# Scattered rows that carry their token and first expert; results side by side; block table earlier in the last chunk

**Profiler page.** The page is one execution under the profiler, slowest core; times in us unless marked ns, Lnnn a source line. Parts: engine busy times, 40 slices in busy tenths (PEclk is TensorE's granted clock), DMA queues, the critical chain, the costliest instruction groups (busy, mean ns, idle before and its releaser), DMA issues.

```text
span 1760.4 us, 34192 instructions
## 1 busy us (share of the span) xinstructions
PE 1454.1 (83%) x9656; PEld 1297.4 (74%) x9657; DVE 1280.4 (73%) x3315; ACT 921.4 (52%) x1435; POOL 846.0 (48%) x1056
## 2 busy tenths in 40 slices
PE   1899999989899994788888878999999899998900
PEld 0677777779898994777877757777777799898800
DVE  4788888766665665888999767878887666665557
ACT  3334444326565652888887863334434276655550
POOL 1454444434455553566666554544444345555520
PEclk9999999999999996899999989999999999999955
DMA  8411111134444443211111101111111345444379
GB/s 282 143 53 50 49 49 49 49 124 135 135 133 133 145 149 119 65 49 48 48 48 48 36 1 50 51 49 49 50 49 49 124 135 148 140 138 133 116 255 347
DMA packets 123829, 176.98 MB, mean 101 GB/s; under 512 B 12976, under 2 KB 105144, under 8 KB 123448
## 3 DMA queue, kind: packets, MB, share of 16 engines
q1 hardware_dynamic: 89384, 95.80, 19.1%
q0 software_dynamic: 25920, 71.86, 11.0%
q10 hardware_dynamic: 8448, 8.39, 1.4%
HBM read 95.78 MB, written 86.70 MB: 104 GB/s over the span
## 4 chain that ended last, share of the span: by engine, by line
PE 39%; issue 20%; DVE 13%; POOL 12%; DMA 7%; ACT 5%; SPq 1%; DVEq 1%; POOLq 1%; another core or an unknown queue 1%; ACTq 0%
PE bank L701 11%; PE bank L703 10%; PE bank L702 10%; POOL lists L422 7%; DMA lists<-a_rows,a_slots 4%; PE bank L837 3%; DVE X L1250 3%; PE bank L937 2%; DMA f_yf<-results 2%; ACT a_rows L547 2%; DVE a_gate_u L1091 1%; POOL a_rows L417 1%; DVE X L1334 1%; ACT a_uh L498 1%; DMA X<-in_L_attn_x 1%
## 5 line engine op out<-in xcount | busy, mean ns | idle before, releaser
L434 POOL DMA_INDIRECT results<-b_yb,b_goal x284 | 291.3, 1026 | 281.9 <-DVE b_yb L1216 202.2
L422 POOL DMA_INDIRECT lists<-a_rows,a_slots x256 | 258.6, 1010 | 148.2 <-issue 104.8
L498 ACT ACTIVATE a_uh<-a_gate_u 128x512 fp32r<-128x512 f32 x128 | 77.1, 625 | 226.3 <-PE bank L703 183.4
L701 PE MATMUL bank<-a_sw2h,a_uh 128*128 128x256 f32 x512 | 153.0, 299 | 47.1 <-DVE a_xtl L965 39.9
L965 DVE TENSOR_TENSOR b_htl<-b_hb,b_hth 128x512 fp32r<-128x512 f32 x142 | 97.9, 689 | 120.5 <-ACT b_hth L498 97.0
L701 PE MATMUL bank<-b_xbth,b_w1h 128*128 128x256 f32 x568 | 173.3, 305 | 11.7 <-issue 10.9
L703 PE MATMUL bank<-b_xbth,b_w1l 128*128 128x256 f32 x568 | 161.6, 284 | 12.4 <-issue 12.1
L701 PE MATMUL bank<-ew_h,b_hth 128*128 x568 | 163.6, 288 | 3.0 <-issue 2.5
L703 PE MATMUL bank<-ew_h,b_htl 128*128 x568 | 161.7, 285 | 5.1 <-issue 4.9
L702 PE MATMUL bank<-b_xbtl,b_w1h 128*128 128x256 f32 x568 | 161.2, 284 | 4.5 <-issue 4.5
L702 PE MATMUL bank<-ew_l,b_hth 128*128 x568 | 161.5, 284 | 2.2 <-issue 2.0
(11 more groups left out here) (202 smaller groups left out, 4803.0 us busy)
## 6 DMA issues: line engine op xcount, KB each, us to landing
b_xb<-lists SPq DMA_DIRECT2D x142, 264.0 KB
t_yg<-results SPq DMA_DIRECT2D x32, 512.0 KB, 4.3
f_yf<-results SPq DMA_DIRECT2D x32, 512.0 KB, 10.9
X<-in_L_attn_x SPq DMA_DIRECT2D x16, 512.0 KB
out<-X ACTq DMA_DIRECT2D x16, 512.0 KB, 7.1
results<-b_yb,b_goal POOLq DMA_INDIRECT x284
lists<-in_c_fill SPq DMA_DIRECT2D x16, 264.0 KB
w_raw_ew<-in_L_ffn_ew SPq DMA_DIRECT2D x2, 2048.0 KB, 14.1
```

The lines of the kernel that those rows point to most:

```text
L422: pool.indirect_dma_start(out=lists, out_offset=bass.IndirectOffsetOnAxis(ap=slots[:, q, k, j:j + 1], axis=0), in_=rows[:, q, j, :], in_of ...
L434: pool.indirect_dma_start(out=results, out_offset=bass.IndirectOffsetOnAxis(ap=goal[:, u, blk:blk + 1], axis=0), in_=YB[:, u % 4, blk, :], ...
L498: return act.activation(o, i, ACT.Copy)
L701: pe.matmul(o, a("h"), b("h"), start=first, stop=False)
```

**Starting point.**

| what | before |
|---|---|
| median of 3 runs | 1764.84 us (1757.13 to 1772.77) |
| profiled execution, its own time | 1762.65 us |
| its span in the trace | 1760.4 us |
| busy over the span: PE, DVE, ACT, POOL | 1454.1, 1280.4, 921.4, 846.0 us |
| a stretch of router steps, 150 to 235 us: PE, DVE, POOL busy | 79.10, 70.39, 42.08 us |
| expert stage, 420 to 600 us: PE, DVE busy | 164.04, 109.07 us |
| the end, 1680 to 1760 us: PE busy, DMA share, rate | 0.00 us, 0.93, 321 GB/s |
| TensorE clock granted, 150 to 320 us | 1.00 |

**Reference program.**

```python
def ffn(x):                      # 8192 tokens, D 256, 8 experts, top 2
    shared = silu(xf @ sw1) * (xf @ sw3) @ sw2           # 256 -> 512 -> 256
    s = sigmoid(xf @ router_w.T)
    _, topk_idx = top_k(s + router_bias, 2)
    gates = s[topk_idx] / (sum of both + 1e-9)
    routed = sum over the 2 experts of gate * (gelu(xf @ ew1[e]) @ ew2[e])   # 256 -> 256 -> 256
    return shared + routed
def attn(x):
    fk, fq = rfft(x @ Wk.T), rfft(x @ Wq.T), each divided by its magnitude
    return x + irfft(cumsum(fk * rfft(x @ Wv.T)) * conj(fq))
x = x + 0.5 * ffn(layernorm(x))
x = x + attn(layernorm(x))
x = x + 0.5 * ffn(layernorm(x))
```

**Patch.** The scattered row now carries twice its token number as a float and, beside it, the base of its first expert, the same in both rounds. GpSimd writes the number once a chunk, before the slots are known; VectorE computes the base with two operations. The expert stage works out the result row: the token number plus one where the row's first expert is not the block's. The results of a token stand side by side, so one transfer loads both. The block table is computed at the start of the last chunk, has a wide form of it through one more product, and is written out earlier; three of the eight fills of list ends are issued by ScalarE, and a Gelu on one column is run in the last chunk.

```diff
--- before.py
+++ after.py
@@ -51,7 +51,7 @@
 HM = NF - 1
 TINY = 1e-30
 
-DVE_A, DVE_T, POOL_T, ACT_T = 84, 36, 20, 8
+DVE_A, DVE_T, POOL_T, ACT_T = 88, 36, 20, 8
 
 
 C_ID, C_TRI, C_ONE, C_RESE, C_RESJ = 0, 128, 256, 384, 416
@@ -81,14 +81,12 @@
     w[0] = 1.0 / D
     inv = np.concatenate([w * np.cos(ang.T), -w * np.sin(ang.T)]).astype(np.float32)
     inv[NF] = (1.0 - 2.0 * (np.arange(D) % 2)) / D
-    tok = np.zeros((P, TOPK, TILES), np.int32)
-    tok[:, 0] = p[:, None] + P * np.arange(TILES)[None, :]
-    tok[:, 1] = tok[:, 0] + TOKENS
-
-    fill = np.zeros((2 * SPARE, ROW), np.int32)
-    fill[:, D] = 2 * TOKENS + np.arange(2 * SPARE)
+    tok = (TOPK * (p[:, None] + P * np.arange(TILES)[None, :])).astype(np.float32)
+
+    fill = np.zeros((2 * SPARE, ROW), np.float32)
+    fill[:, D] = TOPK * (TOKENS + np.arange(2 * SPARE))
     sign = ((1.0 - 2.0 * (np.arange(D) % 2)) / D).astype(np.float32).reshape(1, D)
-    return {"c_main": c, "c_sign": sign, "c_fwd": fwd, "c_inv": inv, "c_tok": tok.reshape(P, 2 * TILES), "c_fill": fill}
+    return {"c_main": c, "c_sign": sign, "c_fwd": fwd, "c_inv": inv, "c_tok": tok, "c_fill": fill}
 
 
 class Tally:
@@ -144,14 +142,15 @@
 
 
         lists = nc.dram_tensor("lists", (E * CAP + SPARE, ROW), F32, kind="Internal").ap()
-        results = nc.dram_tensor("results", (2 * TOKENS + 2 * SPARE, D), F32, kind="Internal").ap()
+        results = nc.dram_tensor("results", (TOPK * (TOKENS + 2 * SPARE), D), F32, kind="Internal").ap()
 
 
         X = sb("X", [P, TILES, D], F32)
         EW = {(w, h): sb(f"ew{w}_{h}", [P, E * KD * HR], F32R) for w in (1, 2) for h in "hl"}
         gates = sb("gates", [P, 2, TILES], F32)
         cst = sb("cst", [P, C_END], F32)
-        tok = sb("tok", [P, 2 * TILES], I32)
+        tok = sb("tok", [P, TILES], F32)
+        block_e = sb("block_e", [P, PAIRS], F32)
         tri_b = sb("tri_b", [P, P], BF16)
         ones_b = sb("ones_b", [P, P], BF16)
         carry = sb("carry", [P, E], F32)
@@ -169,6 +168,7 @@
         bias_r = sb("bias_r", [P, J, E], F32)
         fft_eps = sb("fft_eps", [P, 1], F32)
         tiny = sb("tiny", [P, 1], F32)
+        warm = sb("warm", [P, 1], F32)
         ident = cst[:, C_ID:C_ID + P]
         tri_f = cst[:, C_TRI:C_TRI + P]
         ones_f = cst[:, C_ONE:C_ONE + P]
@@ -201,6 +201,7 @@
         prob = place("a", "prob", [P, J, E], F32, (tail_at + 31) // 32 * 32)
         inc_b = place("a", "inc_b", [P, 2, E, J], BF16, where["prob"] + 4 * J * E)
         slots = place("a", "slots", [P, 2, 2, J], I32, where["inc_b"] + 4 * J * E)
+        wide = small[:, 3:7].rearrange("p a j e -> p (a j e)")
         calc, blocks = small[:, 0:2].rearrange("p a j e -> p (a j) e"), small[:, 2].rearrange("p j e -> p (j e)")
 
         raw_sw = [{1: place("w", "raw_sw1", [P, 2 * FS], F32, where["rows"]),
@@ -227,7 +228,7 @@
         WF = {h: place("t", f"wf{h}", [P, KD, 3, D], F32R) for h in "hl"}
         XA = {h: place("t", f"xa{h}", [P, KD, N], F32R) for h in "hl"}
         FK = place("t", "fk", [P, J, D], F32)
-        YG = place("t", "yg", [P, 2, J, D], F32)
+        YG = place("t", "yg", [P, J, TOPK, D], F32)
         XN = place("t", "xn", [P, J, D], F32)
         SQ = place("t", "sq", [P, 2 * J, D], F32)
         KV = place("t", "kv", [P, J, D], F32)
@@ -239,7 +240,7 @@
         WI = place("t", "wi", [P, 2, D], F32)
         RB = place("t", "rb", [P, 2 * J, NF + 1], F32)
 
-        YF = place("f", "yf", [P, 4, 2, J, D], F32)
+        YF = place("f", "yf", [P, 4, J, TOPK, D], F32)
 
         bank = ctx.enter_context(nc.psum_tensor("bank", [P, 8, 512], F32))
 
@@ -265,6 +266,7 @@
                                                    sem("slots_ok"))
         s_hps, s_sig, s_u, s_uh, s_ul = sem("h_ps"), sem("sig_ok"), sem("u_ok"), sem("u_hi"), sem("u_lo")
         s_ops, s_xout, s_gated = sem("o_ps"), sem("x_out"), sem("gates_ok")
+        s_tok = sem("row_numbers")
         s_scat = [sem("scattered0"), sem("scattered1")]
 
         s_ends, s_tcol, s_trow, s_table, s_tail = (sem("ends_ok"), sem("table_col"), sem("table_ps"), sem("table_ok"),
@@ -289,7 +291,7 @@
 
         x_d = x.rearrange("b s d -> (b s) d").rearrange("(t p) d -> p t d", p=P)
         out_d = out.rearrange("b s d -> (b s) d").rearrange("(t p) d -> p t d", p=P)
-        res_d = results[0:2 * TOKENS, :].rearrange("(k t p) d -> p k t d", p=P, k=2)
+        res_d = results[0:TOPK * TOKENS, :].rearrange("(t p k) d -> p t (k d)", p=P, k=TOPK)
         YW = [32 * n for n in TURNS]
 
         block = ctx.enter_context(nc.Block())
@@ -314,7 +316,7 @@
                 sp.dma_start(raw_ew[i + 1][:].rearrange("p e k n -> p (e k) n"),
                              src.rearrange("e (k p) n -> p (e k) n", p=P)).then_inc(s_raw_e[i], 16)
 
-            fill = c_fill.bitcast(F32)
+            fill = c_fill
             sp.dma_start(lists[E * CAP:E * CAP + SPARE, :], fill[SPARE:2 * SPARE, :]).then_inc(s_spare, 16)
 
             def load_x(c, par, half):
@@ -325,15 +327,15 @@
 
             def phase_b(layer):
                 sp.wait_ge(s_ends, layer + 1)
-                for e in range(E):
+                for e in range(E - 3):
                     end = sp.value_load(table[0:1, 2 * PAIRS + e:2 * PAIRS + e + 1], min_val=e * CAP,
                                         max_val=e * CAP + TOKENS)
                     sp.dma_start(lists[bass.ds(end, BR), :], fill[e * BR:(e + 1) * BR, :]).then_inc(s_tail, 16)
                 sp.wait_ge(s_spare, 16)
-                sp.wait_ge(s_table, layer + 1)
+                sp.wait_ge(s_table, 2 * layer + 2)
                 sp.wait_ge(s_tail, E * 16 * (layer + 1))
-                for h in range(2):
-                    sp.wait_ge(s_scat[h], J * 16 * CH * (layer + 1))
+                for i in range(2):
+                    sp.wait_ge(s_scat[i], J * 16 * CH * (layer + 1))
                 p0 = PAIRS * layer
 
                 def step(n, slot, q):
@@ -356,8 +358,8 @@
 
             def load_results(c, par, half):
                 atleast(sp, s_comb, c)
-                for k in range(2):
-                    sp.dma_start(YG[:, k, :, :], res_d[:, k, bass.ds(c * J, J), :]).then_inc(s_yg, 16)
+                sp.dma_start(YG[:].rearrange("p j k d -> p j (k d)"),
+                             res_d[:, bass.ds(c * J, J), :]).then_inc(s_yg, 16)
                 if isinstance(c, int) and c == 0:
                     sp.dma_start(WI[:], c_inv.rearrange("(k p) n -> p k n", p=P)).then_inc(s_inv, 16)
 
@@ -370,8 +372,8 @@
 
             def load_last(c, slot, q):
                 atleast(sp, s_fc, c - 3)
-                for k in range(2):
-                    sp.dma_start(YF[:, slot, k, :, :], res_d[:, k, bass.ds(c * J, J), :]).then_inc(s_f[slot], 16)
+                sp.dma_start(YF[:, slot].rearrange("p j k d -> p j (k d)"),
+                             res_d[:, bass.ds(c * J, J), :]).then_inc(s_f[slot], 16)
 
             sp.wait_ge(s_yok, 2 * PAIRS)
             run_steps(sp, load_last, 0, 4, CH, CH, 4)
@@ -410,19 +412,17 @@
                         rstd_of(1 - par, s + (v0 + 4))
                     if inside(s + 1, CH):
                         c, g, q = s + 1, s + (g0 + 1), 1 - par
+                        atleast(pool, s_scat[q], half * 128 + (J * 16 * CH * layer + 128 * par))
+                        pool.tensor_copy(rows[:, q, :, D:D + 1],
+                                         tok[:, bass.ds(c * J, J)].unsqueeze(2)).then_inc(s_tok, 1)
+                        pool.wait_ge(s_tok, g + 1)
                         pool.wait_ge(s_slot, g + 1)
+                        apart(pool)
                         for k in range(TOPK):
-                            for h in range(2):
-                                atleast(pool, s_scat[h], g * 64 + 32 * k)
-                                ch.link(pool.tensor_copy(rows[:, q, 2 * h:2 * h + 2, D:D + 1].bitcast(I32),
-                                                         tok[:, bass.ds(c * J + (k * TILES + 2 * h), 2)].unsqueeze(2)))
-                                ch.settle()
-                                apart(pool)
-                                for j in (2 * h, 2 * h + 1):
-                                    pool.indirect_dma_start(
-                                        out=lists,
-                                        out_offset=bass.IndirectOffsetOnAxis(ap=slots[:, q, k, j:j + 1], axis=0),
-                                        in_=rows[:, q, j, :], in_offset=None).then_inc(s_scat[h], 16)
+                            for j in range(J):
+                                pool.indirect_dma_start(
+                                    out=lists, out_offset=bass.IndirectOffsetOnAxis(ap=slots[:, q, k, j:j + 1], axis=0),
+                                    in_=rows[:, q, j, :], in_offset=None).then_inc(s_scat[q], 16)
 
                 return step
 
@@ -439,7 +439,7 @@
                 run_steps(pool, step, 0, 12, PAIRS - 11, PAIRS, 12)
 
             pool.wait_ge(s_small, 1)
```

(65 more changed lines are left out.)

**Outcome.** Slower: a run takes 2.6% more time than it did.

The changed kernel takes 1811.71 us in the median, 1795.87 to 1818.90, against 1764.80 us, 1756.46 to 1772.77, of the kernel before on the same chip: a ratio of 1.026, with a 95% interval of 1.0225 to 1.0294. It is slower.

A forecast was written before the change was run, and what follows sets the result against it. The prediction had TensorE busy 79 of 85 us in the router stages and the last 80 us bound by transfers. Gains of 11 (router steps), 6 (block table) and 3 (end) sum to 20 us: 1764.8 to 1745, range 1728 to 1760.

The forecast's parts named there:

- The step that failed: Router steps: without copies and landing waits, scatters end 2 to 3 us earlier and ScalarE's wait for landed rows nearly vanishes.
- The other side: Router steps: eight scatters hold each other up, or added VectorE work and wider addresses cost 0.5 us; near 1780; slower 0.07.
- The gain of 0.4 us a step: Router stages: VectorE waits less for ScalarE, net of its added operations; 11 us over 28 steps of both layers.
- The block table was to save 6 us: End of each router stage: table made earlier, overlapping TensorE; 2.5 to 3 us a layer, 6 us with the early Gelu table.
- The end: Last 80 us, bound by transfers at 321 GB/s: 2 KB pieces instead of 1 KB may give 3 us.

**Why the prediction was wrong.**

It gave 1745 us, 20 below the kernel before, and the kernel took 1811.71, 47 above.

**The main cause is the train of scatters.** Without the copy and the wait for a landing between them, GpSimd issues the eight scatters of a chunk 0.30 us apart. While such a train is under way, TensorE's increments, the counts by which it tells others that a product is done, reach ScalarE and VectorE late. After a chunk's last down product (the shared expert's second product) ScalarE starts 0.65 us late in the median and up to 3.82, against 0.04 and at most 0.10 before. The semaphore of the router product, which stands ahead of a sigmoid that TensorE needs, changes 2.4 us late in the median and at least 0.7 in every repeated step, against 0.01 before. By the records TensorE's products run on meanwhile without a break: the next 30 products of 512 columns start 0.23 us apart. So it looks to be the signal that is late and not the work, though the profile models the ends of products and doesn't measure them. ScalarE then makes its sigmoid late. TensorE waits for it, 1.4 us a time in seven of eight steps of a stretch of the first router stage and less in the second, where it waits for the transposed rows too. In 7 of the first stage's 13 repeated steps the granted clock falls to the 1.2 GHz level (23.9 us at half clock, none before; about 12 us lost, as an estimate). The repeated steps grow from about 21.35 us to 23.7 and 23.0 in the median; on average a step loses 1.4 us, 36 us in all.

With one GpSimd copy of 0.19 us and its 0.82 us of issue put ahead of each pair of scatters, and all else as changed, the two delays were 0.04 and 0.01 us again and the kernel took 1751.64 us against 1749.07. With the trains cut to four, it took 1747.00 against 1749.07; the down product's delay was 0.83 us, but the router product's 0.01. With the trains whole and each refill of the rows written twice, so that ScalarE is later by about the wait that it had lost, it took 1812.82 against 1748.42, the router product's semaphore 1.1 us late in the median: a later refill alone doesn't bring the time back.

**The step that failed** is the one that took the copies and waits between the scatters for pure cost: without them, "scatters should end some 2 to 3 us earlier", and nothing else happen. They did end 2.7 us earlier (11.0 us after their slots were known, 13.6 before), and ScalarE's wait for landings did vanish (16.6 us in eight steps before, no row after), both as forecast. But the copies had kept the scatters apart; without them the scatters were issued 0.30 us from each other, each still 0.96 us long, and the sum had no term for what that does to TensorE's increments, 36 us.

**The other side was named, with another mechanism and a third of the size.** The prediction's sentence on how it could be wrong had the eight scatters holding each other up on their own queue, 0.5 us a step, and an end near 1780 us. The scatters don't hold each other up: they are as long as before. They hold up the increments of an engine that has nothing to do with them, at 1.4 us a step on average. The trace before had a sample of it: at its end eight scatters follow each other and VectorE's last copy starts 7.3 us after the product that it needs, with "remote" as the releaser.

**The gain of 0.4 us a step was sized about right, for a kernel without the loss.** The forecast had VectorE free a little earlier, so that TensorE waits less for the transposed rows. With the train of eight cut in two by a wait for the first round's landing, a step took 20.97 us in the median, 0.4 less than before, and TensorE's wait for those rows fell from 11.7 to 8.7 us in eight steps. The 26 repeated steps were 9 us shorter, where 11 were forecast for 28. (The profiles are of different chips, but steps with spaced scatters took 21.5 us on each of three.) ScalarE's wait for landings had not gone there, 11.8 us in eight steps. That kernel still took 1747.00 us against 1749.07, the same, since its last steps took 22.7 and 23.3 us where the kernel before had 19.5 and 18.2: 8 us given back.

**The block table was to save 6 us and the last steps lost 11** (19.5 to 23.7 and 18.2 to 25.1 us). The forecast had the table made ahead of TensorE's work in the last chunk and its making overlap TensorE. But TensorE stood waiting for it, 2.9 us against 1.7 before. The table's chain on VectorE ran from 395.12 to 397.73 us, behind the gates of the same chunk, and TensorE was there at 394.94. Its products, done at 398.66, then released VectorE only at 404.56, 2.2 us after the last scatter of the train. Even with spaced scatters and all fills on SyncE's queue TensorE waited 2.6 and 2.2 us for the table, against 1.7 and 1.6 before, and 3.5 us for the last low part of the hidden values as before: the saving of 2.5 to 3 us a layer isn't there. The place alone isn't to blame for the 11 us: with the table put back and the trains left, the last steps took 26.9 and 30.5 us. Part of the loss is that of the three fills which ScalarE issues beside SyncE's. With the scatters spaced, the last increment of the first router stage was 2.9 us late with these fills on ScalarE's queue and 0.98 with all on SyncE's, and the last step took 22.6 and 19.6 us; the last step of the second stage took 20.9 us in both, against 18.2 before, and why stays open.

**The end gave what was forecast.** From the landing of the last result to the end 72.6 us became 68.9, where 3 us were forecast for transfers of 1,024 KB with results side by side. Here the rows compare (the transfers of 512 KB before took 10.9 us from issue to landing, 32 of them):

```profile
f_yf<-results SPq DMA_DIRECT2D x16, 1024.0 KB, 11.3
```

Twice the bytes took nearly the same time, and the rate near the end, over some 45 us, rose from 374 to 398 GB/s. The other 5 us of the shorter end are luck. They lie ahead of that landing: there the kernel before lost 7.3 us to its late increment, and in the profiled execution after the last copy started 0.04 us after its product. In the kernel that writes each refill twice it was 7.4 us late again.

**Expert stage 2** took 281.3 us against 267.5 in the one profile. It had 18.3 us at half clock against 6.8, of which half is lost time if TensorE had work throughout, about 6 us more (an estimate). In the other kernels of this study the stage took 261.6 to 273.5 us. Both kernels have trains of result scatters and late increments in it (about half of TensorE's semaphore changes come over 0.3 us late in either); what makes the rest of the difference stays open. The address operation on VectorE was not tried by itself.

How a train delays an increment isn't shown. The trace has the semaphore itself change late (at 220.28 us for a product done at 216.53) and the waiting instruction start 0.02 us after that; where the signal was held on its way to the semaphore it doesn't tell.

**What to carry to other kernels.**

A small operation or a wait between DMA issues can be doing work that no row credits it with: before taking it out, look for a place in the same trace where such issues already run back to back, and see how late the waiting engines start there. When an engine's idle time ends by "remote" long after the record of the product it needs, compare that product's end with the start of the waiter, step by step, and see whether the maker's next instructions run on; together they separate a late signal from late work. Do it for every product that others wait for: here the product looked at first was late at no cost in one kernel, and another was late in every kernel that lost time in its steps. A train broken in two, or spaced by one 0.2 us copy for each pair, was enough here, and then the shorter chain showed its 0.4 us a step.

**What the hardware showed that was not expected.**

- The increment of a chunk's last down product, 0.04 us from the product's recorded end to ScalarE's start when scatters come in pairs, arrives 0.65 us late in the median and up to 3.82 with trains of eight, 0.83 and at most 0.89 with trains of four. That of the router product is 2.4 us late in the median with trains of eight and on time, 0.01 us, with pairs and with trains of four. At the end of the kernel before it was 7.3 us for VectorE.
- The Trainium skill, page "TensorE: Matmul & The Clock Gate", section "The cost: per-tile semaphore tail", says of products packed as tiles of the array that their increments serialize, and gives a formula for the tail; for one tile and one increment it makes an estimate of 0.06 us. The 0.04 us without trains agree in size; the delays of 0.65 to 3.82 us in trains are ten to sixty times that, and the page's rule doesn't cover them.
- Three fills issued from ScalarE's queue beside SyncE's made the last increment of a router stage 2.9 us late where all from one queue left 0.98; the second router stage's last increment went from 2.3 to 0.43 us, without a shorter step. This is with the scatters in pairs, one profile each.
